# Eight pairs of source tiles, 152 list steps, and the upper weight product moved to the tails

### Which function is being tuned?

```python
def _pool_max(h, edge_src, edge_dst):
    pooled = jax.ops.segment_max(h[edge_src], edge_dst, num_segments=N)
    cnt = jax.ops.segment_sum(jnp.ones((edge_dst.shape[0],), h.dtype), edge_dst, num_segments=N)
    return jnp.where((cnt > 0)[:, None], pooled, jnp.zeros((), h.dtype))
...
h1 = jax.nn.relu(embeddings @ Wp1.T + bp1)
p1 = _pool_max(h1, edge_src, edge_dst)
x = jax.nn.relu(jnp.concatenate([embeddings, p1], axis=1) @ Wm1.T + bm1)
p2 = _pool_max(x, edge_src, edge_dst)
y2 = jax.nn.relu(jnp.concatenate([x, p2], axis=1) @ Wm2.T + bm2)
x = _layernorm(y2 + x, ln2_g, ln2_b)
p3 = _pool_max(x, edge_src, edge_dst)
y3 = jax.nn.relu(jnp.concatenate([x, p3], axis=1) @ Wm3.T + bm3)
x = _layernorm(y3 + x, ln3_g, ln3_b)
```

### What does the change do?

The pairs go from five to eight, so that the pools go from 20 to 17 and the chunks of a layer from 160 to 136. The list gets 152 steps. `product_before` and `set_aside` are gone; `post_product` multiplies the upper and the lower weight blocks and adds the bias by a bf16 product of ones with three parts of the bias, prepared by VectorE ahead of the first aggregation. The preparation takes its bias in the same way, and its loop is written anew. The last groups of source tiles in the first aggregation are (21), (22), (23, 24) instead of (21, 22), (23), (24). The first weight shares the semaphore of x (not shown). The core of the diff:

```diff
--- before.py
+++ after.py
@@ -37,7 +37,7 @@
 BACK = FAR - 1
 PADS_PER_NODE = 3
 
-GROUPS0 = [range(0, 5), range(5, 10), range(10, 14), range(14, 18), range(18, 21), range(21, 23), range(23, 24), range(24, NT)]
+GROUPS0 = [range(0, 5), range(5, 10), range(10, 14), range(14, 18), range(18, 21), range(21, 22), range(22, 23), range(23, NT)]
 
 AROUND = BACK + CB + BACK
 QUARTERS = 4
@@ -49,7 +49,7 @@
 BY_TILE, TILE_SHIFT = 4195, 19
 assert all((n * BY_TILE) >> TILE_SHIFT == n // SRC for n in range(N)) and N * BY_TILE < 1 << 24
 
-PAIRS = 5
+PAIRS = 8
 POOLS = [(2 * i, 2 * i + 1) for i in range(PAIRS)] + [(t,) for t in range(2 * PAIRS, NT)]
 NPOOL = len(POOLS)
 CELLS = NPOOL * NP
@@ -71,7 +71,7 @@
 RING = 8
 HALF = RING // 2
 
-T = 136
+T = 152
 CAP = T * P
 ROUNDS = T // RING
 NONE_ROW = CAP
@@ -215,6 +215,9 @@
         need_i = sb("need_i", [1, len(GROUPS0)], I32)
         reach_i = sb("reach_i", [1, BLOCKS + 1], I32)
 
+
+        BIASES = ("bp", "bm1", "bm2", "bm3")
+        bias_b, ones_b = sb("bias_b", [P, len(BIASES), D], BF16), sb("ones_b", [P, P], BF16)
         ident, ones = sb("ident", [P, P]), sb("ones", [P, P])
         before = sb("before", [P, P])
         row0 = sb("row0", [P, P])
@@ -726,6 +728,8 @@
             def take_list():
                 pool.wait_ge(left_ready, 1)
                 pool.wait_ge(il_zeroed, 16 * 4)
+
+                pool.wait_ge(bias_ready, 1)
                 pool.dma_start(listF[:, :], bass.AP(tensor=IL.tensor, offset=IL.offset + CELLS, ap=[[T, P], [1, T + 2]])
                                ).then_inc(list_in, 16)
                 pool.dma_start(idx_f[:, :, :], IL[0:CELLS, :].rearrange("(g p c) o -> p g (c o)", g=NPOOL, p=P)).then_inc(idx_in, 16)
@@ -1131,8 +1135,20 @@
                 hold(v, "dve", x_ready, NG * layer + c + 1)
 
             v.wait_ge(weights_in, 16 * N_WEIGHT_LOADS)
-            v.wait_ge(x_in, 32)
+            v.wait_ge(x_in, 48)
             v.wait_ge(il_zeroed, 16 * 4)
+            link(v.tensor_copy(ones_b[:, :], ones[:, :]))
+            for n, name in enumerate(BIASES):
+                row, left_over = rows[name][0][:, :], h_rest[:, 0, :]
+                one_of, parts = h_parts[:, 0, :, :], bias_b[:, n, :]
+                link(v.tensor_copy(one_of[:, 0, :], row))
+                link(v.tensor_tensor(left_over, row, one_of[:, 0, :], ALU.subtract))
+                link(v.tensor_copy(one_of[:, 1, :], left_over))
+                v.tensor_tensor(one_of[:, 2, :], left_over, one_of[:, 1, :], ALU.subtract)
+                link(v.tensor_scalar(parts, one_of[:, 0, :], ident[:, 0:1], None, ALU.mult))
+                link(v.scalar_tensor_tensor(out=parts, in0=one_of[:, 1, :], scalar=ident[:, 1:2], in1=parts, op0=ALU.mult, op1=ALU.add))
+                link(v.scalar_tensor_tensor(out=parts, in0=one_of[:, 2, :], scalar=ident[:, 2:3], in1=parts, op0=ALU.mult, op1=ALU.add))
+            v.sem_inc(bias_ready, 1)
             for g in range(len(GROUPS0)):
                 for c in range(NG):
                     add_group(g, c)
@@ -1309,12 +1325,6 @@
                 v.tensor_tensor(h_parts[0:ROWS, n % H_SLOTS, 2, :], h_rest[0:ROWS, n % 2, :], h_parts[0:ROWS, n % H_SLOTS, 1, :], ALU.subtract
                                 ).then_inc(low_done, 1)
 
-            def set_aside(l, t):
-
-                v.wait_ge(pg_ready, l * NT + t + 1)
-                v.tensor_tensor(xT[:, :, t * P:(t + 1) * P], halves(bank[6][:, 0:D]), halves(rows[f"bm{l + 1}"][0][:, :]), ALU.add
-                                ).then_inc(pg_free, 1)
-
             for s in POOLS[0]:
                 pick(s)
                 less_high(0, s)
@@ -1333,8 +1343,6 @@
                                 less_high(l, s)
                             if at == (1 if first else 5):
                                 less_mid(l, s)
-                    if i - 3 in TURNED:
-                        set_aside(l, TURNED[i - 3])
                     for r in range(steps_by(l, i - 1), steps_by(l, i)):
                         running_max(l, r)
                     if l == 0 and at == 6 and g < NG:
@@ -1862,25 +1868,27 @@
                 block_product(c, 1, W2s)
             pe.wait_ge(t_free, 2 + 8 * NG)
             pe.wait_ge(whole_ready, 1)
-            for c in range(NG + 1):
-                if c < NG:
-
-                    pe.wait_ge(r_ready, NG + c + 1)
-                    for j in range(GT):
-                        g = GT * c + j
-
-                        pe.wait_ge(back_free, max(1, g + (1, -3, -3, -3, -2)[j]))
-                        for f in range(FH):
-                            last = pe.transpose(bank[j % 4][:, f * P:(f + 1) * P], nodes(HT, c, j, f), ident[:, :])
-                        last.then_inc(back_ready, 1)
-                if c:
-
-                    pe.wait_ge(x_ready, NG * XR["L2"] + c)
-                    turn(tile_of(XB, c - 1), c - 1, TP["prep"])
-                    pe.wait_ge(tp_free, 1 + NT * TP["prep"] + GT * c)
-                    for j in range(GT):
-                        product(c - 1, "prep", [(nodes(xT, c - 1, j, f), Wps[:, f, :]) for f in range(FH)]
-                                + [(row0[:, :], rows["bp"][0][:, :])], j)
+            pe.wait_ge(bias_ready, 1)
+            def turn_back(c):
+                pe.wait_ge(r_ready, NG + c + 1)
+                for j in range(GT):
+                    g = GT * c + j
+
+                    pe.wait_ge(back_free, max(1, g + (1, -3, -3, -3, -2)[j]))
+                    for f in range(FH):
+                        last = pe.transpose(bank[j % 4][:, f * P:(f + 1) * P], nodes(HT, c, j, f), ident[:, :])
+                    last.then_inc(back_ready, 1)
+
+
+            turn_back(0)
+            for c in range(NG):
+                if c + 1 < NG:
+                    turn_back(c + 1)
+                pe.wait_ge(x_ready, NG * XR["L2"] + c + 1)
+                turn(tile_of(XB, c), c, TP["prep"])
+                pe.wait_ge(tp_free, 1 + NT * TP["prep"] + GT * (c + 1))
+                for j in range(GT):
+                    product(c, "prep", [(nodes(xT, c, j, f), Wps[:, f, :]) for f in range(FH)] + [(ones_b[:, :], bias_b[:, 0, :])], j)
 
             def pick_chunk(l, i):
                 g, at = divmod(i, FH * CHUNKS)
@@ -1912,17 +1920,6 @@
                 for f in range(FH):
                     last = pe.transpose(bank[7][:, f * P:(f + 1) * P], XD[:, t, f * P:(f + 1) * P], ident[:, :])
                 last.then_inc(xt_ready, 1)
-
-            def product_before(l, t, Wm):
-
-                u = l * NT + t
-                if u:
-                    pe.wait_ge(pg_free, u)
-                if l:
-                    pe.wait_ge(xt_free, u - NT + 1)
-                for f in range(FH):
-                    last = pe.matmul(bank[6][:, 0:D], xT[:, f, t * P:(t + 1) * P], Wm[:, f, :], start=f == 0, stop=f == FH - 1)
-                last.then_inc(pg_ready, 1)
 
             for l, Wm in enumerate((Wm1s, Wm2s, Wm3s)):
                 for i in range(NCHUNK):
@@ -1936,8 +1933,6 @@
                                 pe.wait_ge(picks_built, s + 1)
                             pe.wait_ge(low_done, n + 1)
                     pick_chunk(l, i)
-                    if i - 2 in TURNED:
-                        product_before(l, TURNED[i - 2], Wm)
                     if l and i in TURNED:
                         turn_tile(l, TURNED[i])
                     if i == scan_at(l) - 1:
@@ -1966,11 +1961,14 @@
                     n = l * NT + t
                     out = bank[4 + t % 2][:, 0:D]
                     if t < 2:
-                        pe.wait_ge(pg_free, NT * (l + 1))
+                        if l:
+                            pe.wait_ge(xt_free, NT * l)
                         pe.wait_ge(chunk_free, NCHUNK * (l + 1))
                     else:
                         pe.wait_ge(zp_free, n - 1)
-                    pe.matmul(out.rearrange("p (h n) -> p h n", h=FH), ident[:, :], xT[:, :, t * P:(t + 1) * P], start=True, stop=False)
+                    for f in range(FH):
+                        pe.matmul(out, xT[:, f, t * P:(t + 1) * P], Wm[:, f, :], start=f == 0, stop=False)
+                    pe.matmul(out, ones_b[:, :], bias_b[:, l + 1, :], start=False, stop=False)
                     pe.wait_ge(merged, n + 1)
                     for f in range(FH):
                         last = pe.matmul(out, acc[:, f, t * P:(t + 1) * P], Wm[:, FH + f, :], start=False, stop=f == FH - 1)
```

More of the change, by code:

```diff
@@ L329, in build @@
         slow_in, slow = sem("slow_in"), sem("slow")
-        small_ready, w0_in = sem("small_ready"), sem("w0_in")
+        small_ready, bias_ready = sem("small_ready"), sem("bias_ready")
         hi_ready, split_ready, lo_ready = sem("hi_ready"), sem("split_ready"), sem("lo_ready")
@@ L358, in build @@
         zp_ready, zp_free = sem("zp_ready"), sem("zp_free")
-        pg_ready, pg_free = sem("pg_ready"), sem("pg_free")
         x_done = sem("x_done")
@@ L493, in _ @@
```

(6 more changed lines are left out.)

### What did one profiled run look like?

The page is one execution under the profiler, slowest core; times in us unless marked ns, Lnnn a source line. Parts: engine busy times, 40 slices in busy tenths (PEclk is TensorE's granted clock), DMA queues, the critical chain, the costliest instruction groups (busy, mean ns, idle before and its releaser), DMA issues. The chain is left out here.

```text
span 2308.8 us, 30225 instructions
## 1 busy us (share of the span) xinstructions
PE 1823.5 (79%) x9970; PEld 1381.3 (60%) x9970; DVE 1383.8 (60%) x2516; ACT 580.1 (25%) x1195; POOL 1312.3 (57%) x1300
## 2 busy tenths in 40 slices
PE   4307874778799998899977778779999898898894
PEld 3206764667789987888855445435765356564363
DVE  8991111015644546533454467998379996579995
ACT  1100000000455452455544322222311003111015
POOL 4777777777777777777100234672546723556530
PEclk7757987898899998999987989999999999999997
DMA  8785331324455552555531366896567853567722
GB/s 315 285 299 179 115 109 35 115 86 138 114 158 146 143 149 75 149 142 142 157 97 32 123 230 248 294 336 213 188 217 245 281 177 103 198 236 261 264 63 72
DMA packets 173488, 400.03 MB, mean 173 GB/s; under 512 B 46309, under 2 KB 80150, under 8 KB 169894
## 3 DMA queue, kind: packets, MB, share of 16 engines
q1 hardware_dynamic: 124502, 333.20, 43.0%
q0 software_dynamic: 48848, 65.06, 10.2%
HBM read 268.92 MB, written 129.21 MB: 172 GB/s over the span
## 5 line engine op out<-in xcount | busy, mean ns | idle before, releaser
L1900 PE MATMUL bank<-o_ring,h_parts 126*128 126x392 bf16 x3600 | 655.2, 333 | 86.5 <-DVE XA L1275 51.6
L748 POOL DMA_INDIRECT rings<-pool_in,list_src x408 | 407.2, 998 | 419.9 <-DVE rings L1287 206.3
L1900 PEld LDWEIGHTS bank<-o_ring,h_parts 126*128 126x128 bf16 x3600 | 339.2, 98 | 379.1 <-DVE XA L1275 124.3
L722 POOL DMA_INDIRECT places_and_list<-il_val,il_idx x392 | 435.1, 1110 | 133.3 <-issue 131.3
L1275 DVE TENSOR_TENSOR XA<-bank,XA 128x784 f32<-128x784 f32 x456 | 436.6, 970 | 63.1 <-PE bank L1900 62.6
L663 POOL DMA_INDIRECT adjacency<-total,place_i x392 | 376.8, 961 | 126.3 <-issue 116.2
L1052 DVE TENSOR_TENSOR lo_ring<-a_ring,hi_ring 128x640 fp32r<-128x640 f32 x250 | 204.1, 826 | 264.2 <-ACT x_hi_ring L1478 259.8
L1785 PE MATMUL bank<-xT,a_ring 128*128 128x256 f32 x650 | 158.4, 394 | 161.9 <-DMA a_ring<-adjacency 157.3
L1760 PE MATMUL bank<-hi_ring,x_hi_ring 128*128 128x320 f32 x1000 | 235.1, 317 | 27.2 <-DVE lo_ring L1052 18.6
L1472 ACT ACTIVATE hi_ring<-a_ring 128x640 fp32r<-128x640 f32 x250 | 184.3, 737 | 228.1 <-DMA a_ring<-adjacency 195.7
L1785 PEld LDWEIGHTS bank<-xT,a_ring 128*128 128x128 f32 x650 | 127.3, 198 | 184.1 <-issue 162.1
(11 more groups left out here) (274 smaller groups left out, 1938.8 us busy)
## 6 DMA issues: line engine op xcount, KB each, us to landing
a_ring<-adjacency SPq DMA_DIRECT2D x315, 320.0 KB
running_max<-rings SPq DMA_DIRECT2D x102, 512.0 KB, 3.9
adjacency<-AT SPq DMA_DIRECT2D x25, 1600.0 KB, 5.6
o_ring<-picks SPq DMA_DIRECT2D x50, 784.0 KB, 5.8
o_ring<-places SPq DMA_DIRECT2D x25, 784.0 KB, 8.0
picks<-o_ring SPq DMA_DIRECT2D x25, 784.0 KB, 6.0
a_ring_b<-adjacency SPq DMA_DIRECT2D x60, 320.0 KB, 5.0
h_rows<-pool_in SPq DMA_DIRECT2D x75, 125.0 KB
```

Of the source, the lines that this page charges most:

```text
L722: pool.indirect_dma_start(out=IL, out_offset=bass.IndirectOffsetOnAxis(ap=il_idx[:, t:t + 1], axis=0), in_=il_val[:, t:t + 1], in_offset=N ...
L748: pool.indirect_dma_start(out=g_ring[:, u, :], out_offset=None, in_=H[l], in_offset=bass.IndirectOffsetOnAxis(ap=list_src[:, t:t + 1], axis=0)
L1900: last = pe.matmul(out[o], h_parts[0:ROWS, m % H_SLOTS, part, f * P:(f + 1) * P], o_ring[0:ROWS, m % O_SLOTS, cols[o]], start=part == 0 an ...
```

### How fast was the old version?

| what | us |
| --- | --- |
| median of 3 runs (2306.12 to 2310.87) | 2310.67 |
| the profiled execution | 2310.31 |
| its span in the profile | 2308.8 |
| TensorE (PE) matmul busy | 1823.5 |
| VectorE (DVE) busy | 1383.8 |
| GpSimd (POOL) busy | 1312.3 |
| ScalarE (ACT) busy | 580.1 |
| pick matmuls, 3600 | 655.2 |
| maxima of the chunks on DVE, 456 | 436.6 |
| list steps on DVE, 408 | 195.0 |

### What did the forecast say?

The prediction took the last block's picks to be bound by TensorE in pairs and VectorE in single tiles, its tails by TensorE. From 2310.7 us, picks -55, tails +33 and elsewhere -8 gave about 2282 us, range 2262 to 2302.

### Faster or slower?

New time over old: 1.0089, so slower.

The changed kernel took 2327.5 us (median of 5 runs, 2321.1 to 2332.9) against 2307.2 us of the kernel before in the same comparison: 1.0089 of it, 95% interval 1.0062 to 1.0115. It is slower by about 20 us where 29 us less had been forecast.

What follows compares the result with a forecast made beforehand.

Steps and rivals of the forecast that it cites:

- That the pick stages would shrink by 55 us: Last block, three layers: pick stages 55 us shorter, 3 in the first layer, 25 in the second, 27 in the third.
- That the first layer would save 3 us in spite of its pairs: First layer's picks: next pair's pick holds VectorE up, 25 to 26.8 us between pairs, three more paid; only 3 us saved.
- That fewer chunks outweigh the longer list: Picks of each layer: chunks from 160 to 136 outweigh list steps from 136 to 152, at 0.47 us a step on VectorE.
- That the tails cost 33 us: Tails of 25 tiles: two products and a bias row replace an identity product; +13 us first layer, 10 in each other.
- That the part ahead gains 8 us: Ahead of the last block: cheaper bias in the preparation -3 us, last source tiles grouped in the first aggregation -5.
- The way to the other side: First layer's pair chain stays 26.8 us, denser list fills DMA engines; picks save only 20, tails cost 35: 2318; slower 0.06.
- Its second reason: In the way to the other side: the denser list steps fill the DMA engines in every layer.
- The sum itself: Whole kernel: 2310.7 - 55 (picks) + 33 (tails) - 8 (elsewhere), about 2282 us.

### Why was the prediction wrong?

The changed kernel is slower by 20 us because, in the three stages where chunks of picks and list steps alternate on VectorE, that engine stands idle for 190.9 us in place of 115.0, and this is more than the 62.1 us of work that the change takes off it; the tails add 31.0 us, and the part ahead gives back 27.6. Three waits grew, by 110 us together, while the waits for TensorE's products ahead of the maxima fell from 62.6 to 7.4 us. The running maxima of the list go through a ring of eight steps stored by fours, and the steps now come at 1.49 a chunk and no longer 1.13: VectorE waited 60.7 us for those stores where it had waited 0.8, and 32.9 us for gathered rows where it had waited 6.1. In the first layer it stood 53.3 us in place of 29.7 until ScalarE had shifted the next pair's picks. Storing by two steps alone took 28.5 us off the 2327.5, comparing the next pair later alone 46.5, both together 66.4, to 2261.1 us, with VectorE's work within 6 us of the same. So it is shown by removal that the waits for stores and for shifts hold the changed kernel up. Neither edit was made to the kernel before, and nothing removed the waits for gathered rows; how much of each wait the change added is therefore told by the traces alone. The 3600 products that pick were also busy 670.3 us in place of 655.2, with a lower granted clock; what that added was not separated.

- **That the pick stages would shrink by 55 us.** This step failed, by 69 us: they grew by 13.8. It had been built from durations of instructions: 38 single chunks at 1.7 us with list steps between them, a pair at its 16.6 us of TensorE. In the third layer the pairs took 138 us where 130 had been forecast, the 38 single chunks 74 where 65, the last 34 chunks 34 where 31. In those 38 VectorE was busy only 61.6 us of the 74.0: its work was forecast rightly, its waits were missing. No term held the round trips that each list step depends on. The kernel before had almost no store wait (0.8 us); its slack was enough at 1.13 steps a chunk, and not at 1.49. Spreading the steps from 1.49 to 1.30 a chunk, with nothing else changed, brought the store waits from 60.7 back to 10.4 us and the time to 2303.7 us. The second and third layer gained 4.1 and 7.7 us, where 25 and 27 had been forecast; with two-step stores alone they were 15.3 and 16.5 us shorter than before. Of the rest of the miss, some 10 us in each, no run shows the cause; the waits for gathered rows, 32.3 us in all, were still there.
- **That the first layer would save 3 us in spite of its pairs.** The mechanism was seen, VectorE held up once per pair by the next pair's pick, and its size was wrong: the stage grew by 25.6 us. Pairs stood mostly 26.7 to 28.4 us apart, longer than the 24.5 to 26.8 before, and three more of them were paid so. With the comparisons two and four chunks later the distance was about 20 us and the stage 50.0 us shorter. The forecast kept the old period, though more list steps had to pass through the same engine between two comparisons. That this is what lengthened it is an inference: the mean of seven distances, 27.1 us, was 25.7 with the steps spread to 1.30 a chunk, and 26.8 with two-step stores.
- **That fewer chunks outweigh the longer list.** With five pairs and everything else as changed, 136 list steps a layer took 2265.6 us and 152 steps 2309.4: 16 steps more in a layer cost 44 us, of which 24.0 are VectorE's own time; the forecast had counted only that own time. Going on from there to eight pairs cost another 18 us in the order the change has: the waits for stores went from 11.6 to 60.7 us, those for the shifts from 35.4 to 53.3. With the waits repaired eight pairs and 152 steps took about as long as five and 136 unrepaired (2261.1 and 2265.6 us), and five pairs with the same repairs were not run.
- **That the tails cost 33 us.** Right, 31.0: 12.1, 10.4 and 8.5 us in the three. In the first layer's tail TensorE is still without a gap, and one tile takes 2.06 us in place of 1.52, the 0.54 us of the forecast. The bias row, whose 0.11 us had been an estimate, takes 0.11 from its start to that of the next product:

```profile
1605.76 1.03 PE L1970 MATMUL bank<-Wm1s,xT 128*128 128x256 f32 x4
1606.62 0.27 PE L1971 MATMUL bank<-bias_b,ones_b 128*128 128x256 bf16 x1
1606.73 1.03 PE L1974 MATMUL bank<-Wm1s,XA 128*128 128x256 f32 x4
...
1607.82 1.03 PE L1970 MATMUL bank<-Wm1s,xT 128*128 128x256 f32 x4
```

- **That the part ahead gains 8 us.** Right in direction, and 27.6 us by size. The statistics after the first aggregation begin 14.5 us earlier (547.6 in place of 562.1 us), where 5 had been forecast from VectorE's additions alone. The work had moved forward: between 500 and 525 us, while GpSimd still scatters, TensorE is busy 19.3 us in place of 6.8. The likely reason, which no run isolates, is that tile 21 alone has to wait for fewer edges than 21 and 22 together. The preparation gives 8 us where 3 were forecast; its bias product is bf16 in place of fp32 and its loop was written anew, and the two were not separated. The other 5 us were not traced.
- **The way to the other side** that the prediction named, the pair chain and the denser list, was the right one, at 2318 us and with far too small a chance, 0.06 for slower. Its second reason was half right: it spoke of DMA engines filled by the list steps. As a mean they were not full, 0.70 to 0.74 in the pick stages, and 0.76 to 0.84 once the waits were repaired. But in 19 of the 21 waits of over 1 us for a store their share was 0.96 or more. What VectorE's slack of four steps did not span was such a burst: one store landed 10.0 us after its issue, behind two large loads in the same queue. With a slack of six steps and the same bytes the store waits fell to 6.3 us. The Trainium skill, page "DMA: Bandwidth & Descriptors", section "Issuing engines are not separate DMA queues", says that transfers run on the same 16 engines whichever engine issued them. No run here issued the stores from another engine, so whether that would help is open.

The sum itself, 2310.7 - 55 + 33 - 8, is 2280.7 and had been written as about 2282; nothing hangs on it.

### What carries over to other kernels?

When a change packs more steps of a ring into the same time, compare the time of the steps that a buffer's slack holds with the longest landing time of its transfers, in a burst of other transfers, not with the wait seen before: a wait of 0.8 us says that the slack was enough, not how much of it was left. A wait put in program order between two kinds of work stops both, so place it where its producer is surely done; moving two comparisons by two and four chunks gave 46.5 us without any work saved. And before fewer and larger pieces are bought with a longer remainder, price the remainder alone, by a run that changes nothing else.

### What did the runs show of the hardware?

A store of 512 KB, median 4.7 us from issue to landing, took 10.0 us when two loads of 784 KB had been issued 3 to 4 us ahead of it in the same queue; the DMA engines were 0.97 busy in these 10 us, at 357 GB/s, while the mean over the stage was 0.74. With the stores split into 256 KB the second and third pick stage got shorter and their mean rate rose, from 253 and 244 GB/s to 266 and 254. In the first pick stage TensorE was busy 230.0 of 322.6 us, and its mean granted clock was 0.88 of the 2.4 GHz level. Before, it had been busy 242.5 of 297.0 us at 0.96, and with the later comparisons 223.6 of 272.6 us at 0.91. What the lower clock cost was not measured by itself.
